# Mixture-of-experts output rows: scattered by the experts instead of gathered by the combine

**Profiler page.** One profiled execution on the slowest core, in us unless ns is written; L12 is line 12 of the kernel. 1 busy time (PEld: TensorE's weight loads), 2 busy tenths in 40 slices (PEclk: granted clock), 3 DMA queues, 4 the chain that ended last, 5 costly groups with the idle time before them and its releaser, 6 DMA issues. The chain is left out here.

```text
span 2605.5 us, 42056 instructions
## 1 busy us (share of the span) xinstructions
PE 1869.7 (72%) x10000; PEld 1496.9 (57%) x10000; DVE 1515.4 (58%) x3473; ACT 1004.0 (39%) x2313; POOL 1667.7 (64%) x1580
## 2 busy tenths in 40 slices
PE   1799678777777981998188666767666219999950
PEld 0689544433444881998077544444444219999950
DVE  8999565555554231665666566666666206666642
ACT  0688200000000331665333455555553116666630
POOL 0677677777776005887411577777773369888866
PEclk9999886778776975999599788898896559999985
DMA  8211133333334003664200233333333236666634
GB/s 315 64 48 49 55 105 103 104 105 105 104 104 86 0 0 111 241 227 170 49 21 20 74 107 107 108 108 108 108 108 45 88 110 229 234 250 228 241 123 120
DMA packets 140969, 305.09 MB, mean 117 GB/s; under 512 B 45888, under 2 KB 91526, under 8 KB 128267
## 3 DMA queue, kind: packets, MB, share of 16 engines
q0 software_dynamic: 64736, 130.55, 18.7%
q1 hardware_dynamic: 59680, 157.15, 16.9%
q10 hardware_dynamic: 16520, 17.01, 2.0%
HBM read 251.82 MB, written 46.23 MB: 114 GB/s over the span
## 5 line engine op out<-in xcount | busy, mean ns | idle before, releaser
L858 PE MATMUL p_part<-edge_rows,one_hot 128*125 128x256 f32 x1664 | 623.4, 493 | 297.7 <-DVE one_hot L664 123.9
L858 PEld LDWEIGHTS p_part<-edge_rows,one_hot 128*125 128x125 f32 x1664 | 327.0, 229 | 555.2 <-DVE one_hot L664 208.5
L599 POOL DMA_INDIRECT edge_rows<-xn_d,gather_idx x416 | 396.8, 954 | 137.8 <-issue 124.9
L599 POOL DMA_INDIRECT edge_rows<-xj_d,gather_idx x416 | 395.0, 950 | 136.5 <-issue 116.0
L1321 POOL TENSOR_TENSOR w_lo_e<-w_raw_early,w_hi_e 128x512 fp32r<-128x512 f32 x288 | 367.5, 1297 | 52.1 <-ACT w_hi_e L1275 50.2
L738 DVE TENSOR_TENSOR node_sums<-node_sums,p_part 125x256 f32 x416 | 175.1, 421 | 199.5 <-PE p_part L858 196.6
L348 POOL DMA_INDIRECT edges_d<-w_raw_early,edge_pos x175 | 169.8, 970 | 123.1 <-DVE edge_pos L438 65.4
L607 ACT ACTIVATE gather_idx<-sorted_edges 128x4 int32 (+1 forms) x214 | 42.5, 201 | 524.4 <-PE p_part L858 485.9
L1356 DVE CAST h_hi_e<-p_H_e 128x512 fp32r<-128x512 f32 x192 | 132.8, 692 | 188.6 <-ACT p_H_e L1292 188.6
L620 ACT ACTIVATE att<-a_rows,edge_rows 128x125 f32 x416 | 160.4, 397 | 211.9 <-DMA edge_rows<-xj_d,gather_idx 210.8
L1292 ACT ACTIVATE p_H_e<-p_H_e,bias_up_e 128x256 f32<-128x256 f32 x384 | 155.9, 446 | 203.2 <-PE p_H_e L1393 119.4
(11 more groups left out here) (317 smaller groups left out, 3996.6 us busy)
## 6 DMA issues: line engine op xcount, KB each, us to landing
w_raw_early<-in_f_w SPq DMA_DIRECT2D x74, 1024.0 KB, 7.1
w_raw_e<-in_f_w SPq DMA_DIRECT2D x24, 1024.0 KB, 5.4
rows_e<-rows_d SPq DMA_DIRECT2D x50, 256.0 KB, 4.4
rows_d<-zero_rows SPq DMA_DIRECT2D x24, 512.0 KB, 10.5
y_d<-out_rows_e ACTq DMA_DIRECT2D x48, 256.0 KB, 8.3
edge_rows<-xn_d,gather_idx POOLq DMA_INDIRECT x416, 2.7
edge_rows<-xj_d,gather_idx POOLq DMA_INDIRECT x416, 2.8
bias_down_e<-in_f_b SPq DMA_DIRECT2D x48, 128.0 KB, 6.3
```

Source lines behind the costliest of these rows:

```text
L599: g.indirect_dma_start(out=rows[:, s, :], out_offset=None, in_=table, in_offset=bass.IndirectOffsetOnAxis(ap=idx[:, s // QT, s % QT:s % QT ...
L858: nc.tensor.matmul(part[s % 4][0:P, 0:D], hot[:, s, :], rows[:, s, 0:D], start=True, stop=True).then_inc(summed, 1)
```

**Starting point.**

| what | before |
|---|---|
| median of 3 runs | 2608.36 us |
| profiled execution, its time / its span | 2607.62 us / 2605.5 us |
| mean granted TensorE clock (share of full) | 0.837 |
| expert stage, layer 0 / layer 1 | about 1037 to 1233 us / 2135 to 2517 us |
| TensorE busy between 2300 and 2400 us | 100.0 of 100 us, granted clock 1.00 |
| GpSimd busy between 2300 and 2400 us | 87.3 of 100 us |
| GpSimd, low part of one weight quarter | 1.30 us, 8 a chunk |
| ScalarE, high part of one weight quarter | 0.63 us, 8 a chunk |
| VectorE, one pass over 128x512 (two for each quarter of the hidden rows) | 0.69 us |
| indirect DMA of 125 partitions, on GpSimd: dispatch / combine | 1.19 us / 1.21 us |
| indirect DMA of 128 partitions, on GpSimd (edge rows) | 0.95 us |
| "issue" between two of them | 0.30 us |
| weight loads issued by SyncE around 2302 us | 2301.94 and 2303.19 us |
| first 65 us: DMA busy share, rate | 0.85, 315 GB/s |
| VectorE waits for SyncE's first copy-out of a normalized row tile | 3.5 us, once |

**Task.**

```python
# layer 0, x: [3125, 256], E = 8, C = 489
idx = argmax(softmax(x @ gate_w + gate_b)); prb = its probability
pos = rank of the token among those of its expert; kept = pos < C
buf = zeros((E, C, D)).at[idx, pos_safe].set(x, mode='drop')
hmid = relu(einsum('ecd,edf->ecf', buf, w1) + b1[:, None, :])      # f = 1024
ybuf = einsum('ecf,efd->ecd', hmid, w2) + b2[:, None, :]
y = ybuf[idx, minimum(pos, C - 1)] * (prb * kept)[:, None]
# layer 1: top 2 of 8, gelu instead of relu, no capacity
out = sum over e of w_dense[:, e:e+1] * (gelu(x @ W1[e] + b1[e]) @ W2[e] + b2[e])
```

**Patch.** Each dispatched row now has 264 elements; element 256 carries 1 plus the row of the output that this row is meant for (2 x node + pick in layer 1). The source tiles are padded to 128 partitions, whose additional three send to rows behind the list. In layer 1 all rows of the first pick are sent, then the index is raised by one (after waiting for those transfers), and the second pick follows. In `experts`, VectorE computes for each chunk the target rows from the index (rows that hold none go to rows behind the output), GpSimd sends the chunk's two output tiles there by two indirect DMAs of 128 partitions, and ScalarE's store is gone. VectorE takes over two of GpSimd's eight low parts in a chunk. SyncE, before it loads the rows of a chunk, now also waits for the targets of the chunk that had the buffer. `combine` loads rows in node order with 5 plain DMAs. The output buffer of layer 0 is filled with zeros at the start (dropped rows are never sent), behind the other fills in SyncE's queue. GpSimd's loop is unrolled.

```diff
-            self.xn_all = sb("x_normed", [P, T + 1, D])
-            self.xn = self.xn_all[:, 0:T, :]
+            self.xn_all = sb("x_normed", [128, T + 1, RW])      # RW = 264
+            self.xn = self.xn_all[0:P, 0:T, 0:D]
...
 # prepare, sync
+                for r in range(0, N, ZR * P):
+                    m = min(ZR * P, N - r)
+                    sp.dma_start(k.yt[0][r:r + m, :].rearrange("(p t) c -> p (t c)", p=P),
+                                 zero[0:P, 0:m // P * D]).then_inc(zeroed, 16)
...
                 one_ahead(sp, xs_free)
+                sp.wait_ge(blanked, 1)
                 keep(T - 1, 1)
...
 # route, gpsimd
-                for t in range(T):
-                    for i in range(picks):
+                for i in range(picks):
+                    if i:
+                        g.wait_ge(scattered, 16 * T)
+                        g.tensor_scalar(ids, ids, 1.0, None, ALU.add).then_inc(iotas, 1)
+                        g.wait_ge(iotas, 6)
+                    for t in range(T):
                         g.indirect_dma_start(
                             out=k.buf[layer], out_offset=bass.IndirectOffsetOnAxis(ap=k.slots[:, i, t:t + 1], axis=0),
-                            in_=k.xn[:, t, :], in_offset=None).then_inc(scattered, 16)
+                            in_=k.xn_all[:, t, :], in_offset=None).then_inc(scattered, 16)
...
 # experts, sync: one iteration n of the loop
                         sp.wait_ge(turned, n + 2)
+                        sp.wait_ge(to_ready, n + 2)
                         load_rows(n + 3, other)
                         sp.wait_ge(w_lo[1], (n + 1) * Q)
                         load_w(1, e2, h)
-                        sp.wait_ge(w_lo[0], (n + 2) * Q)
+                        sp.wait_ge(w_lo[0], (n + 2) * Q // 2)
+                        sp.wait_ge(w_lo_v, (n + 2) * Q // 2)
                         load_w(0, e3, other)
...
 # experts, scalar
-                def store(n, h):
-                    s.wait_ge(biased, 2 + n + 1)
-                    s.dma_start(ybuf[bass.ds(n * CH, CH), :].rearrange("(t p) c -> p t c", p=128),
-                                y[h][:, :, :]).then_inc(y_out[h], 16)
...
 # experts, gpsimd
+                def send(n, h):
+                    g.wait_ge(to_ready, n + 1)
+                    g.wait_ge(biased, 2 + n + 1)
+                    for t in range(nt):
+                        g.indirect_dma_start(
+                            out=yt, out_offset=bass.IndirectOffsetOnAxis(ap=to[h][:, t:t + 1], axis=0),
+                            in_=y[h][:, t, :], in_offset=None).then_inc(y_out[h], 16)
+
                 def step(n, h, last):
                     for q in range(Q):
                         low(1, 1 - h, n + 1, q)
-                        if not last:
+                        if not last and q % 2 == 0:
                             low(0, h, n + 2, q)
...
-                with g.Fori(0, chunks // 2 - 1) as r:
-                    for h in range(2):
-                        step(r * 2 + h, h, False)
+                for n in range(chunks - 2):
+                    step(n, n % 2, False)
+                    send(n, n % 2)
...
 # experts, vector
+                def target(m, h, r, sent=True):
+                    ids = rows[h][:, :, D]
+                    v.wait_ge(rows_in[h], r * 16 + 16)
+                    if sent:
+                        v.wait_ge(y_out[h], r * 16 * nt)
+                    v.scalar_tensor_tensor(held[:, :], ids, 0.0, blank[:, h, :], ALU.is_equal, ALU.mult).then_inc(to_held, 1)
+                    v.wait_ge(to_held, m + 1)
+                    v.scalar_tensor_tensor(to[h][:, :], ids, -1.0, held[:, :], ALU.add, ALU.add).then_inc(to_ready, 1)
...
+                def turn(n, h, r, sent=True):
+                    for q in range(Q):
+                        split_h(n + 1, 1 - h, q)
+                        if q == 1:
+                            split_x(n + 2, h)
+                        if q == 2:
+                            target(n + 1, 1 - h, r + h, sent)
+                            low_odd(h, n + 2, 1)
+                    add_bias(n, h, r)
+                    low_odd(h, n + 2, 3)
...
 # combine
-            @block.gpsimd
-            def _(g):
-                for t in range(T):
-                    for i in range(layer + 1):
-                        g.indirect_dma_start(
-                            out=held[i][:, t, :], out_offset=None, in_=k.ybuf[layer],
-                            in_offset=bass.IndirectOffsetOnAxis(ap=k.back[:, i, t:t + 1], axis=0)).then_inc(got[t], 16)
...
             @block.sync
             def _(sp):
+                for r in range(GR):
+                    at = r * GT * P * (layer + 1)
+                    sp.dma_start(rows[:, r * GT:(r + 1) * GT, :], k.yt[layer][at:at + GT * P * (layer + 1), :]
+                                 .rearrange("(t p i) c -> p t (i c)", p=P, i=layer + 1)).then_inc(got[r], 16)
```

More of the change, by code:

```diff
@@ L49 @@
 XJW = 264
+RW = 264
 class Chain:
@@ L157, in __init__ @@
         self.lnt = sb("ln_tmp", [P, 4, T])
-        self.slots = sb("slots", [P, 2, T], I32)
-        self.back = sb("slots_back", [P, 2, T], I32)
+        self.slots = sb("slots", [128, 2, T], I32)
         self.gate = sb("gates", [P, 2, T])
@@ L174, in __init__ @@
         self.xj_d = nc.dram_tensor("xj_d", [N, XJW], F32).ap()
[L176 to L179, removed]
+        self.buf = [nc.dram_tensor("rows0_d", [X * ROW0 + CH + 128 * T, RW], F32).ap(),
+                    nc.dram_tensor("rows1_d", [NCH * CH + CH + 2 * 128 * T, RW], F32).ap()]
+        self.yt = [nc.dram_tensor(f"y{i}_d", [(i + 1) * N + 2 * CH, D], F32).ap() for i in range(2)]
 class Fold:
@@ L257, in prepare @@
         iota_i, tix_i = sb("iota_i", [128, 128], I32), sb("tix_i", [128, ETP], I32)
-        zero = sb("zero_rows", [128, ZR * D])
+        zero = sb("zero_rows", [128, ZR * RW])
         hot_p = [sb(f"hot_row{i}", [128, 4, 128], F32R) for i in range(PC)]
@@ L267, in prepare @@
         psr = c.enter_context(nc.psum_tensor("p_sumrow", [128, 512], F32))
-        IOTAS = 13
+        IOTAS = 14
         x_in, edges_in, w_in = sem("x_in"), sem("edges_in"), sem("w_in")
-        consts, iotas = sem("consts"), sem("iotas")
+        consts, iotas, blanked = sem("consts"), sem("iotas"), sem("blanked")
         prefilled, zeroed = sem("prefilled"), sem("zeroed")
@@ L299, in _ @@
                         sp.dma_start(buf[r:r + m, :].rearrange("(p t) c -> p (t c)", p=128),
-                                     zero[:, 0:m // 128 * D]).then_inc(zeroed, 16)
+                                     zero[:, 0:m // 128 * RW]).then_inc(zeroed, 16)
                         fills += 1
+                for r in range(0, N, ZR * P):
+                    m = min(ZR * P, N - r)
+                    sp.dma_start(k.yt[0][r:r + m, :].rearrange("(p t) c -> p (t c)", p=P),
+                                 zero[0:P, 0:m // P * D]).then_inc(zeroed, 16)
+                    fills += 1
                 def keep(t, done):
@@ L342, in _ @@
                 ch.link(g.tensor_copy(tix[:, :], tix_i[:, :]))
+                g.memset(k.xn_all[96:128, 0:T, :], 0.0).then_inc(blanked, 1)
                 g.sem_inc(consts, 1)
@@ L1001, in route @@
         cx, cix, cix_i = sb("cx", [1, NCH + 2]), sb("cix", [1, NCH + 2]), sb("cix_i", [1, NCH + 2], I32)
[L1002 removed]
+        rev_i, node_i, id_i = sb("rev_i", [P, T, X], I32), sb("node_i", [P, T], I32), sb("id_i", [P, T], I32)
+        ids = k.xn_all[0:P, 0:T, D]
         pT, pL, pC, pN = [ps(f"p_T{i}") for i in range(2)], ps("p_L"), ps("p_cum"), ps("p_tot")
@@ L1023, in _ @@
                 g.iota(rev_i[:, :, :], pattern=[[0, T], [-1, X]], base=X, channel_multiplier=0).then_inc(iotas, 1)
-                g.iota(node_i[:, :], pattern=[[P, T]], base=X * ROW0 + CH, channel_multiplier=1).then_inc(iotas, 1)
+                g.iota(node_i[:, :], pattern=[[128, T]], base=X * ROW0 + CH, channel_multiplier=1).then_inc(iotas, 1)
+                g.iota(k.slots[:, 0:picks, :], pattern=[[128 * T, picks], [128, T]], base=(X * ROW0 + CH, NCH * CH + CH)[layer],
+                       channel_multiplier=1).then_inc(iotas, 1)
+                g.iota(id_i[:, :], pattern=[[P * picks, T]], base=1, channel_multiplier=picks).then_inc(iotas, 1)
                 g.iota(cix_i[:, :], pattern=[[1, NCH + 2]], base=0, channel_multiplier=0).then_inc(iotas, 1)
                 g.wait_ge(slots_ready, 1)
-                for t in range(T):
-                    for i in range(picks):
+                for i in range(picks):
[4 more added lines that the diff above has]
+                    for t in range(T):
                         g.indirect_dma_start(
                             out=k.buf[layer], out_offset=bass.IndirectOffsetOnAxis(ap=k.slots[:, i, t:t + 1], axis=0),
-                            in_=k.xn[:, t, :], in_offset=None).then_inc(scattered, 16)
+                            in_=k.xn_all[:, t, :], in_offset=None).then_inc(scattered, 16)
```

(70 more changed lines are left out.)

13 lines of the change are left out of this document (6 added, 7 removed).

**Forecast.** TensorE bounded the experts at 11.57 us a chunk, until the new wait closed a 14.2 us loop. 2608 - 48 (last combine) - 10 (first) - 12 (dispatch) + 15 (fills) + 116 (loop) = 2669 us; range 2610 to 2715, 8 times in 10.

**Effect.** New time over old: 1.1125, so slower.

The kernel after takes 2901.35 us (median of 4 runs, 2895.92 to 2908.01) against 2608.05 us of the kernel before (4 runs). The ratio is 1.1125, 95% interval 1.11 to 1.1149: 293 us slower. The profiled execution has a span of 2894.0 us against 2605.5 us, and a mean granted TensorE clock of 0.826 against 0.837.

What follows compares the result with a forecast made beforehand.

Steps and rivals of the forecast that it cites:

- A ring of target, issue, landing, high parts, activations and split: Experts: SyncE's new wait for targets ahead of the weight loads closes a 14.2 us loop; 44 iterations x 2.65 = 116 us lost.
- GpSimd trades two low parts (2.6 us) for two sends (2.5 us), no matter.: Experts, GpSimd: two low parts given up (2.6 us) against two sends taken on (2.5 us) a chunk, counted as no change.
- Last combine: 48 us gained: Last combine: plain loads replace GpSimd's gathers; 88 us become VectorE's 25 plus first load and output store, about 40.
- First combine: 10 us gained, and 3 us lost by clearing the padding in front of the projection.: Layer 0's combine: VectorE already has 40 of 59 us, so about 10 go; the added padding fill costs 3 us.
- Dispatch: 12 us gained.: Dispatch: 75 transfers at 0.95 instead of 1.19 us save 18 us; the wait between the picks takes back 6.
- Zero fills: 12 us lost.: Start: 3.2 MB more zero fills at 315 GB/s, ahead of row copies that VectorE waits for, cost 12 us.
- The way to the other side: Experts: weights land sooner or ScalarE's delay fits the buffers' lead; TensorE keeps 11.57 us, total 2553 us; chance of faster 0.17.

**Why the prediction was wrong.**

The forecast was 2669 us with a range of 2610 to 2715; 2901.35 was measured. The direction and the mechanism held, the size did not. By the stages of the two traces, 184 us of the miss lie in the experts (116 forecast, 300 measured) and 39 us in the last combine (48 forecast as gained, 9 measured).

**The main cause** is one wait in SyncE's in-order queue. Before it loads a chunk's rows, SyncE (which issues the loads) now waits until VectorE has computed the targets of the chunk that had the buffer, late in each step, and both weight loads and the bias stand behind that wait though they don't need it. ScalarE needs them for the next step before it can feed VectorE for the next targets, and this ring takes 18.3 us a chunk, where TensorE's 11.57 us had been the bound. With the two weight loads and the bias issued ahead of the wait and nothing else changed the kernel took 2690.91 us: 210 of the 293 us. The other way round, the kernel before with nothing but a wait at about that place took 2865.41 us, 257 us more.

Point by point:

- *A ring of target, issue, landing, high parts, activations and split, 14.2 us a chunk, 116 us in all.* Right in kind; this is the term that was mis-sized. It measured 18.3 us, 6.8 us a chunk over before, and the experts lost 300 us. Four pieces of the ring failed; the figures are those of one round of 18.55 us. First, I let W1 (the weights of the first product) gate ScalarE, but the bias is issued behind W1 and gates the first activations already: about 1 us for the first pair of activations. Second, its landing to first use took 7.6 us, not 7.1. Third, VectorE takes its work in order, and the split of the next chunk's rows stood ahead of the third quarter's split: 1.0 us. Fourth, I allowed 0.4 us for the targets and they took 2.2. With the bias alone moved ahead of the wait the ring measured 16.5 us and the kernel 2826.52 us.
- *"GpSimd trades two low parts (2.6 us) for two sends (2.5 us), no matter."* True for GpSimd's own time (sends of 0.97 us and 0.30 between). What failed is the step that left out what the added work does to VectorE. Its target operations read two inputs from SBUF and were held until GpSimd's tensor operations ended: 2.2 us for both in the kernel after, which is the fourth piece of the ring above. With the loads ahead of the wait and the targets no longer waiting for the sends, the kernel still took 2678.36 us, and the first target operation, of 128 x 2 elements, 4.8 us. With the same operations reading one input from PSUM (the low parts then subtract zeros, so that part of the weights' split is left out) it took 2611.9 us. Of the 95 us that the experts still lost with the loads put ahead, 66 go with this and 14 with the wait on the sends; 15 us stay unexplained.
- *Last combine: 48 us gained.* It was 9. The vector work and GpSimd's part were read rightly; I priced the plain loads and the output stores as quick, by the total of bytes, and no row showed a load of 125 partitions in this size. The 6.4 MB took 54 us at 119 GB/s, and the output stores came behind them, 20 us after the last addition instead of 7. With each load cut into 112 and 13 partitions, in both combines, the kernel was 32 us faster (2658.58 against 2690.91 us, both with the weights and the bias ahead of the wait).
- *First combine: 10 us gained, and 3 us lost by clearing the padding in front of the projection.* The stretch up to the next dispatch took 817.9 us in both kernels: 4 us won in the combine were given back by the clearing, which took 5.6 us on GpSimd while TensorE waited for it.
- *Dispatch: 12 us gained.* Near, 16.3: the transfers took 0.97 instead of 1.19 us.
- *Zero fills: 12 us lost.* 13.5 measured, but the agreement is luck. I priced the fills at 315 GB/s, 10 us for 3.2 MB. The seven fills, of 125 partitions too, kept SyncE's queue for 25.6 us (125 GB/s); of that only part was lost, since the first copy-out began at 91.0 instead of 82.6 us.
- *The way to the other side, that ScalarE's delay stays within the one-step lead of the buffers.* It did not: the chunks took 18.3 us. The lead is a stock that a ring slower than TensorE uses up once. A delay that comes back in every step has to be compared with the period, not with the lead.

The mended ring and the cut loads were never run together. With the weights and the bias ahead of the wait, the targets not waiting for the sends, and one input in PSUM, the kernel took what the kernel before takes (2611.9 against 2610.12 us), and its last combine still had the loads of 125 partitions. An estimate from these runs, 2611.9 less the 32 us of the cut loads, is about 2580 us: the change need not cost time, if the operations of VectorE that GpSimd holds up can be kept to one input from SBUF without leaving out work. No run here did that; the low parts took 0.68 us (median) with either source, so moving the inputs of the target operations alone might be enough, which is not tested.

The rule of the Trainium skill that bears on the two-input operations is in "GPSIMD Engine Reference", section "Specifications": GpSimd's SBUF interfaces are shared with VectorE, with contention for VectorE instructions that have two SBUF inputs or run in a 2-port mode. The traces agree: with two inputs in SBUF the first target operation took 4.8 us (median), and 0.15 us once one input lay in PSUM.

For the loads it is "DMA: Bandwidth & Descriptors", section "Why a DMA increments its semaphore by 16 and not by 1": a DMA issued from SyncE is cut over the largest number of engines, at most 16, that divides the slowest dimension on both sides. By that rule, 125 partitions go to 5 engines and 112 to all 16. The trace agrees: a DMA share of 0.31 to 0.32 (5 of 16 is 0.31) at 119 to 122 GB/s with 125 partitions, 0.96 over the last combine's loads with 112 and 13.

**What to carry to other kernels.**

In an in-order queue a new wait delays everything behind it: put it behind the loads that don't need it, and follow it around the ring, through every instruction in order on every engine, down to the smallest load. A ring's time is compared with the period of the bound engine; a profile in which no engine is full any more, and one small load is waited for in every step, points to such a ring. Work moved to an idle engine may still share a port with the busy one, and a plain load of 125 partitions can be far slower than one of 128.

**What the runs showed of the hardware that I had not expected.**

- A VectorE operation with two inputs from SBUF waits for GpSimd's tensor operations, and the profile books it as duration: 0.99 and 1.21 us for the two target operations in the kernel after, 1.8 us (median) for the first with the loads put in order, 4.8 us (median of 48) with the wait on the sends gone, each ending within 0.03 us of the end of a GpSimd operation in the rows of the timelines that show both. With one input in PSUM it took 0.154 us. In one kernel it got in after one GpSimd operation, in another only after a row of them; which decides that, no run here settles. GpSimd's own operations did not slow: 1.30 us in the same kernel.
- The plain loads of 125 partitions ran at 119 GB/s, where the DMA engines moved over 400 GB/s while the weight loads ran in the expert stage. Cut into 112 and 13 partitions they ran at 218 GB/s. The output stores of 125 partitions and the zero fills ran about as slowly (133 GB/s, and 3.2 MB in 25.6 us). Whether the indirect transfers of 125 partitions have such a limit is not shown: GpSimd sent 128 KB every 1.5 us, 86 GB/s, in the kernel before. They cost GpSimd 1.19 to 1.21 us, where those of 128 partitions took 0.97.
